# Layer 0 of a graph network: products without the direction's components, three blocks instead of four

### What is the reference?

```python
def _cg_tp(s, v, y0, y1, w_ss, w_sv, w_vs, w_vv0, w_vv1):
    out_s = concat([w_ss * s * y0, w_vv0 * (dot(v, y1) / SQRT3)])
    out_v = concat([(w_sv * s)[:, :, None] * y1, w_vs * v * y0,
                    w_vv1 * (cross(v, y1) / SQRT2)], axis=1)
    return out_s, out_v

y0, y1 = rsh[:, 0], rsh[:, 1:4]
w1 = rbf @ W_rbf
m1_s, m1_v = _cg_tp(msg_s, msg_v, y0, y1, *split(w1))
a = sum(leaky(m1_s @ W_alpha) * alpha_dot)          # 4 heads
alpha = softmax of a over the edges of one destination
val_s = m1_s @ Ws_val
val_v = einsum('ecx,cd->edx', m1_v, Wv_val) * sigmoid(val_s @ Wg)
val_s = sigmoid(val_s)
m2_s, m2_v = _cg_tp(val_s, val_v, y0, y1, w2_ss, ...)
h = concat([m2_s @ Ws_vlin, m2_v @ Wv_vlin])        # by head
agg = segment_sum(alpha * h, dst)
```

### What does the change do?

Where a matrix acts on an outer product of a scalar row and the direction y1, the matrix now acts on the scalar row alone and y1 is multiplied in behind it. A product then takes three blocks of 128 columns instead of four. For the message, the product `w_sv * s` is one row of 64 (not three scaled copies of it); TensorE gives its part as a fourth group of 32 columns, which enters the second product as such. In the second product the part along y1 leaves TensorE as 8 extra columns of each head; VectorE weighs them, spreads them over the three axes and adds them. The dot product takes a fourth term from the squared length of y1, which the setup computes and stores in each record (a record's head goes from 10 to 13 words). Weights are laid out to match.

The orders change too. The product of the message with the value matrices moves from stage b to stage c. ScalarE now makes the masks of both tiles, and VectorE takes the maximum of both in one instruction. Weights are scaled by y0 in PSUM by ScalarE.

```diff
-        def product_scalar(i, u, s, slot, L):
-            for g in range(G):
-                for k in range(3):
-                    last = nc.scalar.activation(t[:, g, lo:lo + 64], s[:, g, :], ACT.Copy,
-                                                scale=rec[:, u % 4, g, L.y + k:L.y + k + 1])
...
 # ScalarE
-                            nc.scalar.activation(into[:, g, :], pT[g][:, :], ACT.Copy).then_inc(copied_.h, 1)
+                            nc.scalar.activation(into[:, g, 0:384], pT[g][:, 0:384], ACT.Copy).then_inc(copied_.h, 1)
+                    def weights_scaled(i, u):
+                        for g in range(G):
+                            last = nc.scalar.activation(pW[:, c], pW[:, c], ACT.Copy, scale=rec[:, u % 4, g, 2:3])
+                    def scaled_by_y0(i, u):
+                        ac.wait_ge(vs_ready.h, vs_ready.done(i, u))
+                        ac.wait_ge(gated.h, gated.done(i, u))
+                        for g in range(G):
+                            last = nc.scalar.activation(second[:, g, 128:320], second[:, g, 320:512], ACT.Copy,
+                                                        scale=rec[:, u % 4, g, 2:3])
+                    def masked(i, u, g):
+                        if g == 0:
+                            ac.wait_ge(minus_ready.h, minus_ready.done(i, u))
+                            ac.wait_ge(leak.h, leak.done(i, u))
+                            ac.wait_ge(xm_t.h, xm_t.free(i, u, 1))
+                        for h in range(4):
+                            last = nc.scalar.activation(xm[:, g, h, :], mb[:, u % 2, g, :], ACT.Identity,
+                                                        bias=a4[:, u % 2, g, h:h + 1])
+                        if g == G - 1:
+                            last.then_inc(xm_made.h, 1)
...
+                        if b: weights_scaled(*b)
+                        if d: copy_product(*d, t2, t2c, h_ready, mT2)
+                        if b: minus(*b)
+                        if c: squashed(*c); scalars(*c)
+                        if d: exponents(*d)
+                        if c: masked(*c, 0); scaled_by_y0(*c)
+                        if a: inputs_copied(*a)
+                        if c: masked(*c, 1)
+                        if b: copy_product(*b, t1, t1c, val_ready, mT1)
 # TensorE
-                        for k in range(4):
+                        for k in range(3):
                             last = nc.tensor.transpose(pT[g][:, 128 * k:128 * k + 128], ...
...
+                        nc.tensor.matmul(hd[:, :, 1:49], mT2[:, g, 0:128], W["hd0a"][:, :], start=True, stop=False)
+                        nc.tensor.matmul(hd[:, :, 1:33], mT2[:, g, 128:256], W["hd0b"][:, :], start=False, stop=False)
+                        last = nc.tensor.matmul(hd[:, :, 33:49], mT2[:, g, 256:384], W["hd0c"][:, :],
+                                                start=False, stop=True)
...
+                        nc.tensor.matmul(pVv[:, g, :], mT1[:, g, 256:384], W["alpha0"][:, :], start=True, stop=True)
+                        nc.tensor.matmul(pPv[:, g, 0:4:3, :], mT1[:, g, 0:128], W["val0b"][:, :], start=True, stop=True)
+                        last = nc.tensor.matmul(pPv[:, g, 1:3, :], mT1[:, g, 128:256], W["val0c"][:, :],
+                                                start=True, stop=True)
...
+                        if e: sums(*e)
+                        if d: product_turned(*d, 0, 1, ...); product_turned(*d, 1, 1, ...)
+                        if c: values(*c, 0); values(*c, 1)
+                        if d: maxima_spread(*d); heads(*d, 0); heads(*d, 1)
+                        if a: inputs_turned(*a, (c, d))   # waits for gated(c), dlt_ready(d)
+                        if b: product_turned(*b, 0, 0, ...); product_turned(*b, 1, 0, ...)
+                        if a: destinations(*a); radial(*a)
+                        if c: logits_turned(*c)
 # VectorE
+                    def dot_joined(i, u):
+                        nc.vector.reduce_sum(t_sum[:, :, :], t_dot.rearrange("p g k c -> p g c k"), AX.X)\
+                    def gates(i, u):
+                        for g in range(G):
+                            last = nc.vector.scalar_tensor_tensor(
+                                gated_v[:, g], th[:, u % 2, g, 64:96].unsqueeze(1).to_broadcast([P, 4, 32]), 1.0,
+                                pPv[:, g], ALU.add, ALU.mult)
+                    def higher_half(i, u):
+                        ve.wait_ge(xm_made.h, xm_made.done(i, u))
+                        nc.vector.tensor_tensor(xm[:, 1], xm[:, 0], xm[:, 1], ALU.max).then_inc(xm_ready.h, 1)
+                    def spread_over_axes(i, u):
+                        for g in range(G):
+                            y = held_y[:, u % 2, g, :].unsqueeze(1).unsqueeze(3).to_broadcast([P, 4, 3, 8])
+                            last = nc.vector.tensor_tensor(
+                                qv[:, u % 2, g].rearrange("p h (k c) -> p h k c", k=3),
+                                hw0[:, u % 2, g, :, 41:49].unsqueeze(2).to_broadcast([P, 4, 3, 8]), y, ALU.mult)
+                    def axes_added(i, u):
+                        held = hw0[:, u % 2].rearrange("p g h f -> p (g h) f")[:, :, 17:41]
+                        nc.vector.tensor_tensor(held, held, qv[:, u % 2].rearrange("p g h f -> p (g h) f"), ALU.add)\
+                            .then_inc(hw_ready.h, 1)
...
+    order of a step: message(b) highest(d) scalars_weighed(b) raised(d) cross_minus(b) one_hot(a) drop(d)
+      vectors_weighed(b) dot_joined(b) cross(b) leaky(c) dot_weighed(b) distances(d) attention(c)
+      cross_weighed(b) logits(c) gates(c) rescaled(e) gated_cross_minus(c, 0) gated_cross_minus(c, 1)
+      weigh(d) keep(e) spread_over_axes(d) axes_held(c) gated_cross(c) axes_added(d) gated_dot(c) higher_half(c)
```

More of the change, by code:

```diff
@@ L274, in build @@
                  msg.rearrange("p u g f -> p (u g f)")]
-        slots = [t[:, 150 * k:150 * k + 150] for t in spare for k in range(3)][0:8]
+        slots = [t[:, 160 * k:160 * k + 160] for t in spare for k in range(3)][0:8]
         assert o[0] <= PEN and PEN >= 8400 + NBX * F
@@ L326, in build, with column @@
         load(W["bet_s"][:, :], A["L0_gnn_beta_s"].rearrange("(c o) -> c o", o=1))
[L327 to L331, removed]
+        def column(name, r0, r1, vector):
+            load(W[name][r0:r1, :], vector.rearrange("(c o) -> c o", o=1))
+        column("sc_a", 0, 32, A["L0_gnn_w2_vv0"])
+        for k in range(1, 4):
+            column("sc_a", 32 * k, 32 * k + 32, A["L0_gnn_w2_vv1"])
+        column("sc_b", 0, 64, A["L0_gnn_w2_ss"])
+        column("sc_b", 64, 96, A["L0_gnn_w2_vs"])
+        column("sc_b", 96, 128, A["L0_gnn_w2_vs"])
+        column("sc_c", 0, 32, A["L0_gnn_w2_vs"])
+        column("sc_c", 32, 64, A["L0_gnn_w2_vs"])
+        column("sc_c", 64, 128, A["L0_gnn_w2_sv"])
         load(W["adr"][:, :], A["L0_gnn_alpha_dot"].rearrange("o h d -> o (h d)"))
@@ L399, in weights_ready @@
             scale("ov3", 96, 128, 128 ** -0.5 / 32 / R2)
-            scale("sc_s", 64, 96, 1 / R3)
-            scale("sc_v", 96, 128, 1 / R2)
-            scale("val0", 96, 128, 1 / R2)
+            scale("sc_a", 0, 32, 0.5 / R3)
+            scale("sc_a", 32, 64, 0.5 / R2)
+            scale("sc_a", 64, 128, 0.5 / R2)
+            scale("sc_b", 0, P, 0.5)
+            scale("sc_c", 0, P, 0.5)
+            scale("val0b", 96, 128, 1 / R2)
+            scale("val0c", 32, 64, 1 / R2)
+            scale("val0c", 96, 128, 1 / R2)
             scale("gam_v", 0, 96, CV ** 0.5)
-            n = 19
+            n = 24
             ve.wait_ge(wprep, n)
-            nc.vector.tensor_scalar_mul(W["svlin0"][0:96, :], W["svlin0"][0:96, :], W["sc_s"][:, :]).then_inc(wprep, 1)
-            nc.vector.tensor_scalar_mul(W["vvlin0"][:, :], W["vvlin0"][:, :], W["sc_v"][:, :]).then_inc(wprep, 1)
+            for name, by in (("hd0a", "sc_a"), ("hd0b", "sc_b"), ("hd0c", "sc_c")):
+                nc.vector.tensor_scalar_mul(W[name][:, :], W[name][:, :], W[by][:, :]).then_inc(wprep, 1)
             ve.wait_ge(wpe, 1)
@@ L926, in edge_loop @@
             heads = [t[:, 0:G * L.wide].rearrange("p (g r) -> p g r", g=G) for t in slots]
-            features_of = [t[:, 0:P] if L.n == 2 else t[:, 20:148] for t in slots]
+            features_of = [t[:, 0:P] if L.n == 2 else t[:, 26:154] for t in slots]
             if L.n == 2:
@@ L1694, in gather, with part @@
                                 .then_inc(gat_in[s4].h, 16)
-                    def part(i, u, sv, ready, used, slot, pooled):
+                    def part(i, u, v, terms, dots, first, ready, used, slot, pooled):
                         po.wait_ge(ready.h, ready.done(i, u))
@@ new lines, in squashed, with scalars @@
+                    def squashed(i, u):
+                        ac.wait_ge(val_ready.h, val_ready.done(i, u))
+                        ac.wait_ge(leak.h, leak.free(i, u, 1))
```

(97 more changed lines are left out.)

360 lines of the change are left out of this document (180 added, 180 removed).

### Where does the old version spend its time?

The page is one execution under the profiler, slowest core; times in us unless marked ns, Lnnn a source line. Parts: engine busy times, 40 slices in busy tenths (PEclk is TensorE's granted clock), DMA queues, the critical chain, the costliest instruction groups (busy, mean ns, idle before and its releaser), DMA issues. The chain is left out here.

```text
span 10096.7 us, 241651 instructions
## 1 busy us (share of the span) xinstructions
PE 8966.6 (89%) x47028; PEld 6291.0 (62%) x47029; DVE 8746.5 (87%) x31527; ACT 6984.0 (69%) x26312; POOL 6587.6 (65%) x9554
## 2 busy tenths in 40 slices
PE   7664399999999999999988999987899998999997
PEld 3323388888888888888875444446444446444445
DVE  8883399999999999999988999993688876999995
ACT  0002288888888888888866666663799986777774
POOL 4777777777777777777544666660577763666661
PEclk9885699999999999999989999995899998999996
DMA  6333222222222222222114444451233353444443
GB/s 246 106 111 116 57 37 37 37 37 37 38 37 37 36 37 37 37 37 36 21 15 105 94 94 95 94 89 31 62 71 71 71 62 85 94 95 94 95 93 55
DMA packets 1478208, 692.09 MB, mean 69 GB/s; under 512 B 1258638, under 2 KB 1349706, under 8 KB 1477962
## 3 DMA queue, kind: packets, MB, share of 16 engines
q0 software_dynamic: 219136, 411.56, 17.0%
q1 hardware_dynamic: 1245736, 274.26, 14.4%
q10 hardware_dynamic: 13218, 4.99, 0.2%
HBM read 515.04 MB, written 171.77 MB: 68 GB/s over the span
## 5 line engine op out<-in xcount | busy, mean ns | idle before, releaser
L1074 PE MATMUL bank<-tp,oh 128*128 128x480 f32 (+1 forms) x2640 | 1266.2, 561 | 152.4 <-DVE tp L1152 126.0
L990 POOL DMA_INDIRECT shared<-table,vsv x990 | 1006.1, 1016 | 552.2 <-issue 212.2
L990 POOL DMA_INDIRECT shared<-table,hw x990 | 988.3, 998 | 536.7 <-issue 230.4
L1066 PE MATMUL bank<-w_fc,hT 128*128 128x448 f32 x2640 | 1221.4, 544 | 3.1 <-ACT hT L1008 3.1
L838 POOL DMA_INDIRECT rec_dst<-ACC x784 | 802.1, 1023 | 356.4 <-issue 246.4
L1691 POOL DMA_INDIRECT gat<-table,rec x880 | 887.9, 1009 | 220.9 <-issue 201.4
L1727 ACT ACTIVATE shared<-bank 128x512 f32<-128x512 f32 x1760 | 943.1, 586 | 124.0 <-PE bank L1802 119.7
L1678 POOL DMA_INDIRECT rec_src<-ACC x784 | 838.5, 1070 | 203.0 <-issue 188.3
L1802 PE MATMUL bank<-ident,tp 128*128 128x128 f32 x7040 | 933.0, 276 | 3.0 <-ACT tp L869 2.0
L990 POOL DMA_INDIRECT shared<-table,msg x660 | 659.7, 1000 | 352.4 <-issue 155.0
L1060 PEld LDWEIGHTS bank<-efT,w_fc 128*128 128x128 f32 x2640 | 454.5, 189 | 662.8 <-ACT efT L1003 590.3
(11 more groups left out here) (295 smaller groups left out, 26039.2 us busy)
## 6 DMA issues: line engine op xcount, KB each, us to landing
rec_dst<-tp SPq DMA_DIRECT2D x44, 900.0 KB, 24.5
ACC<-in_attrs SPq DMA_DIRECT2D x56, 637.0 KB, 5.2
rec_src<-tp SPq DMA_DIRECT2D x44, 730.0 KB, 7.8
ACC<-in_attrs SPq DMA_DIRECT2D x196, 130.0 KB
shared<-table,vsv POOLq DMA_INDIRECT x990
shared<-table,hw POOLq DMA_INDIRECT x990
gat<-table,rec POOLq DMA_INDIRECT x880
rec_dst<-ACC POOLq DMA_INDIRECT x784
```

What stands on the lines that cost most here:

```text
L990: nc.gpsimd.indirect_dma_start(out=gatx[:, u % 4, g, 0:L.row], out_offset=None, in_=tables[L.n][:, :], in_offset=IOff(ap=heads[u][:, g, L. ...
L1066: nc.tensor.matmul(pW[u % 2][:, 0:448], hT[:, u % 2, :], fc2[:, :], start=True, stop=True)\
L1074: done = nc.tensor.matmul(pS[u % 4][:, 0:TW], oh[:, u % 4, g, :], products[u % 4][:, g, 64:64 + TW], start=g == 0, stop=g == G - 1)
```

### What were the times without the change?

| what | value |
|---|---|
| median of 3 runs | 10082.24 us (10081.71 to 10091.8) |
| the profiled execution | 10098.39 us, span 10096.7 us |
| TensorE, matmul busy | 8966.6 us (89%) |
| VectorE busy | 8746.5 us (87%) |
| ScalarE busy | 6984.0 us (69%) |
| GpSimd busy | 6587.6 us (65%) |

### What was expected?

Layer 0's edge loop was taken to be bound by the order of work, with VectorE waiting on ScalarE and TensorE: 9.17 - 0.25 + 0.5 + 0.25 = 9.67 us a step, 220 us more, shaded to 10,290 us, range 10,000 to 10,400.

### Did it help?

The kernel now needs 1.2% more time.

The changed kernel takes 10211.2 us (median of 4 runs, 10210.72 to 10214.24) against 10087.02 us, a ratio of 1.0125 with a 95% interval of 1.011 to 1.014. It is slower by 124 us.

What follows compares the result with a forecast made beforehand.

Steps and rivals of the forecast that it cites:

- The order, not the relief, sets the end; slower: Layer 0's edge loop: order of work outweighs lighter engines; 0.5 us a step more; slower by over 0.2% given 0.66.
- the 0.9 forecast: TensorE in layer 0's loop: four of sixteen transposes and two of eight narrow products per pair fewer, about 0.9 us less.
- VectorE's list gets 0.25 us shorter: VectorE in layer 0's loop: 37 to 31 instructions, many wider, net only 0.25 us less a step.
- The price by width: VectorE instructions priced by elements: 0.35 us for 192, 0.49 for 328; four mask operations of 1.13 us become one of 0.67.
- the 0.8 forecast: VectorE: spreading over axes and adding it back costs about 0.8 us a step.
- VectorE waits 0.5 us for ScalarE's eight masks: After the logits: ScalarE needs near 4.1 us, VectorE has about 3.6 of other work, so it waits some 0.5 us.
- The 3.6 us of other work for VectorE: After the logits: VectorE's work before it needs ScalarE's masks, about 3.6 us.
- Its four terms: ScalarE after the logits: four masks 1.28, y0 copies 0.7, input copies 0.5, four masks 1.28; near 4.1 us with semaphore.
- About 0.25 us more lost while TensorE transposes: During TensorE's 0.66 us of transposes VectorE has only the message addition (0.47); the scaled product moved behind the reduction.
- The sum: Layer 0's step: 9.17 - 0.25 + 0.5 + 0.25 = 9.67 us, 220 us more over 440 steps.

### Why was the prediction right in its direction and too high?

The main cause of the 124 us: the change took work off TensorE (8.96 to 8.04 us a step) and ScalarE (7.92 to 6.97), which had idle time, but not off VectorE, through which every step passes in order. VectorE went from 8.83 to 8.95 us of work and from 0.36 to 0.49 us of waiting, and 440 steps became 0.25 us longer each. Beside VectorE's list stand two branches of the same length, ScalarE's masks and GpSimd's products, so that taking 1.0 us of work off VectorE alone gained only 5 us. The setup adds 10 us, and what follows the loop gives 7 back. The relief of TensorE, done alone in the old kernel, is worth 66 us out of the 0.89 us x 440 = 392 us that it takes off the engine.

Point by point:

- *The order, not the relief, sets the end; slower.* The direction held, and so did the relief: four transposes and four products a step fewer (twelve instructions of 69), 0.92 us against the 0.9 forecast. TensorE idles for 15% of the loop after the change.
- *VectorE's list gets 0.25 us shorter.* This step failed, in sign: it got 0.12 us longer. The price by width was right for the maximum of the masks (0.69 us for 512 elements against the 0.67 forecast), and the two gate instructions took 0.47 us together, less than twice the old 0.35. What was missed: the four-term reduction took 0.595 us where by width little more than the 0.359 of three terms was to be expected, and holding the axes, spreading over them and adding cost 1.0 us of work (what VectorE lost when they were left out) against the 0.8 forecast for spreading and adding, the copy of six numbers alone 0.365.
- *VectorE waits 0.5 us for ScalarE's eight masks.* This step failed, and it is the largest miss: in three of four steps the maximum starts 0.03 us after the last mask with VectorE busy until then, and in the fourth 0.15 us after it. The 3.6 us of other work for VectorE were right (3.62). The chain was mis-sized: 3.59 us from the end of the logits to the last mask, not 4.1. Its four terms add up to only 3.76, so 0.34 was put down to the semaphore, and the first mask starts 0.03 us after the logits. The mechanism is real: with VectorE's list shortened by 1.0 us it did wait for the masks, 0.37 us a step.
- *About 0.25 us more lost while TensorE transposes.* The mechanism held, with half the size: between the masks and the reduction VectorE idles 0.37 us a step after and 0.25 before, 0.12 more. In three of four steps the reduction starts as soon as the transposes end (3489.82 and 3489.85 in one of them). Filling the gap with the one-hot comparison cost 184 us, since its buffer comes free only behind the same transposes, so what the gap is worth stays open.
- *Not in the forecast.* VectorE waits 0.10 us a step for GpSimd's products of the gated vectors, now with a fourth term, and no longer the 0.11 us in front of the one-hot comparison, some of it for TensorE's sums.
- *The sum.* 0.50 us a step was forecast and 0.25 measured: 0.12 of work, 0.12 in the stretch of the transposes, 0.10 for GpSimd, 0.11 less before the one-hot comparison, 0.02 of small waits. That the time came within 80 us of the forecast is partly luck: VectorE's list was 0.37 us a step too low, the wait for the masks 0.5 too high.

GpSimd's share is small in the kernel after, but it is a limit as soon as the others get lighter. Leaving out the whole part that VectorE adds along the direction, 1.0 us of its work, gave 5 us in all; with the second tile's masks back on VectorE as well 27 us; only when GpSimd's dot products of the gated vectors were left out too did the time fall, by 217 us. So the loop is held by three branches of nearly equal length behind the logits and the gates: VectorE's list, ScalarE's masks, GpSimd's products. The rows and the removals agree on this. How much of the 124 us each new piece of work cost, and which of VectorE's instructions would be the cheapest to win back, was not tried.

There is also a small part at the end of the loop's body. From reduction to reduction three of four steps last 9.35 to 9.40 us and the fourth 9.70; before, the step at that place took 9.43 and the next one was shorter for it, 8.92. The rows name what fills the time: VectorE's sequencer branches and loads a block number between the maximum of the masks and the message addition. In this step the addition starts 0.68 us after the maximum ends and the reduction waits for VectorE rather than for the transposes. In the other steps the load costs up to 0.20 us of idle time before the addition, but the transposes end later still. The old order had four mask instructions (1.13 us) in front of the addition in place of one of 0.69, and 0.04 us of idle time there; with those four put back into the new kernel the idle time was 0.0. No run moves the load alone, so what it costs is not shown.

### What carries over to other kernels?

An instruction count is no measure of an engine's load: 37 instructions became 31 and the work grew. Before moving work between engines, list for one step every branch that leaves the busiest engine and comes back to it, with its length; where several are within a few tenths of a microsecond, relief on one of them may buy next to nothing (here 5 us of 10211), and the check is to take one away and see which wait appears. A wait laid to no engine is worth a look at the sequencer's own rows. And an instruction that reads nothing new may still write a buffer that another engine frees late: look at what it overwrites before calling it free to move.

### What did the hardware show?

GpSimd's products over four terms took 486 ns each in the changed kernel and 399 ns when VectorE's spreads and the copy beside them were left out, with nothing else changed on GpSimd. The first row is of the kernel without the added part, the second of the changed kernel:

```profile
L902 POOL TENSOR_TENSOR hw<-tp,rec 128x128 f32<-128x128 f32 x212 | 80.3, 399 | 0.0
```

```profile
L902 POOL TENSOR_TENSOR hw<-tp,rec 128x128 f32<-128x128 f32 x212 | 99.2, 486 | 0.0
```

The two engines slowed each other there: GpSimd took 0.17 us a step more on the very branch that VectorE waits for. What one of them gained the other lost: in one step of the changed kernel GpSimd's two products took 1.06 us and VectorE's two spreads beside them 0.42, in another 0.89 and 0.62. The Trainium skill, page "SBUF — State Buffer", section "Who interferes with whom", says that a VectorE instruction with two inputs in SBUF contends with a GpSimd instruction that reads SBUF, since they share a port pair, and that a copy can take the pair whole. By that rule the spreads (both inputs in SBUF) and the copy are the ones to meet GpSimd; the 486 against 399 ns agrees. That the copy of six numbers took 365 ns for the same reason is likely by the rule, but no run separates it.

The Trainium skill, page "VectorE: DVE Perf Modes", section "Rules for kernel authors", advises for chained operations to minimize their number. Here the number fell by 16% and the work rose by 1.4%, since many of the instructions that are left are wider.

The four-term reduction's 595 ns against 359 for three terms was not expected either. It stayed at 594 between 4,950 and 5,150 us, after the scatters of GpSimd had ended, so those are not the reason; what is was not tested.
